# A two-layer attention and feed-forward kernel on one core: a new order of calls on every engine

### What is the reference?

```python
def reference(...):
    x = x + jnp.tanh(g_xattn[0]) * _L0_xattn_ref(_layernorm(x), ctx_1024, Wq, Wk, Wv, Wo, gq, gk)
    x = x + jnp.tanh(g_ffn[0]) * _L0_ffn_ref(_layernorm(x), W_up, W_gate, W_down)
    x = x + jnp.tanh(g_xattn[1]) * _L1_xattn_ref(_layernorm(x), ctx_1024, pos, pos, Wq, Wkv, Wout, bout)
    x = x + jnp.tanh(g_ffn[1]) * _L1_ffn_ref(_layernorm(x), gate_w, w_gate, w_up, w_down)
    return x

def _L0_xattn_ref(x, c, ...):   # 16 heads of 128
    q, k, v = rmsnorm(x @ Wq, gq), rmsnorm(c @ Wk, gk), c @ Wv
    return softmax(q @ k.T / sqrt(128)) @ v @ Wo

def _L0_ffn_ref(x, ...):        # weights rounded to -1, 0, 1 times mean |W|
    return (silu(x @ wu.T) * (x @ wg.T)) @ wd.T

def _L1_xattn_ref(x, c, ...):   # 32 heads of 8, q and k turned by an axial rope
    return softmax(rope(x @ Wq) @ rope(c @ Wk).T / sqrt(8)) @ (c @ Wv) @ Wout + bout

def _L1_ffn_ref(x, ...):        # 8 experts of 176, the best two weighted
    h = silu(x @ w_gate) * (x @ w_up) * w_te
    return h @ w_down
```

### What was edited?

The functions that took flags (`prv`, `old`, `nxt`, `cur`) are split: the first three batches, the loop body, the last batch of the first layer, the crossing and the last experts have a list of calls of their own on every engine, and each list has a new order. No operation is added or left out: the same projections, turns, splits and products are made. Some waits are added where the new order needs them. The lists of the loop body and parts of the others on the tensor engine are shown; those of the other engines are reordered in the same manner. On DVE, for instance, the opening now has `next_norm(1)` and `next_stats(2)` in the middle of batch 0 and `prep(1)` right after `save_pt(0, 1)`, and the loop body has `next_norm(i + 1)` after the second group rather than after the third.

```diff
@@ -308,23 +308,18 @@
             t = GROUPS * b + g
             return min(t, SLOTS - 1) if isinstance(t, int) else t
 
-        def batches(e, step):
-
-
-
-
-            for i in range(3):
-                step(i, i > 0, i > 1, True)
+        def batches(e, opening, step, last_batch):
+
+            opening()
             with e.Fori(3, B - 1) as i:
-                step(i, True, True, True)
-            step(B - 1, True, True, False)
-
-        def steps(e, step):
-
-
-
-            for i in range(1, B + 1):
-                step(i, i < B, i + 1 < B, i + 2 < B, i + 3 < B)
+                step(i)
+            last_batch(B - 1)
+
+        def steps(e, step, last_step):
+
+            for i in range(1, B):
+                step(i, i + 1 < B, i + 2 < B, i + 3 < B)
+            last_step(B)
 
         def load_kv(e, c):
 
...
@@ -342,7 +337,8 @@
                 _, _, s = layer1_chunk(n)
                 done = chunk_in[n]
                 if n <= EX // 2:
-                    e.wait_ge(v_proj, SLOTS - (3, 2, 1, 1, 0)[n])
+                    for used in (q_proj, k_proj, v_proj):
+                        e.wait_ge(used, SLOTS - (3, 2, 1, 1, 0)[n])
                 else:
                     e.wait_ge(w_done, SLOTS - (2, 1)[n - 1 - EX // 2])
...
@@ -691,12 +749,15 @@
 
             def c_ctx(b):
                 if is_step(b, 0):
+                    e.wait_ge(k_proj, SLOTS)
                     e.wait_ge(v_proj, SLOTS)
                 wait_ge(e, qkv_done, b)
                 e.activation(cT[:, 0, :], ctxT[:, b, :], ACT.Copy).then_inc(c_chi, 1)
 
             def c_inputs(b):
                 e.wait_ge(c_turned, b + 1)
+                if is_step(b, 0):
+                    e.wait_ge(q_proj, SLOTS)
                 e.activation(xaT[:, 0, :], turned_bank(b)[:, 0:D], ACT.Copy).then_inc(c_xhi, 1)
 
             def c_save(b):
...
@@ -1625,7 +1956,10 @@
             def project_v(b, g):
                 wait_ge(e, v_saved, GROUPS * b + g)
                 if g == 0:
+                    e.wait_ge(c_lo, b + 1)
                     wait_ge(e, act_done, 2 * (b - 2) + 1)
+                if is_step(b, 0):
+                    e.wait_ge((lo_second, lo_first, lo_second, lo_second)[g], (1, 3, 2, 3)[g])
                 if g == 1:
                     wait_ge(e, act_done, 2 * (b - 2) + 2)
                 if g == 3:
@@ -1699,8 +2033,8 @@
 
                 if is_step(b, 0):
                     e.wait_ge(sign_done, 4)
-                if half == 0 and is_step(b, B - 1):
-                    e.wait_ge(ft_lo, B)
+                if half == 0:
+                    e.wait_ge(ft_lo, b + 1)
                 t = GROUPS * (b + 1 + half) + (3, 0)[half]
                 e.wait_ge(sub_done, min(t, SLOTS) if isinstance(t, int) else t)
                 wait_ge(e, hid_done, 2 * b + half)
...
@@ -1952,137 +2286,285 @@
                 if c == 3:
                     ins.then_inc(dn_done, 1)
 
-            def layer0_step(i, prv, old, nxt):
+            def opening():
+                project_q(0, 0)
+                project_k(0, 0)
+                project_v(0, 0)
+                project_q(0, 1)
+                turn_q(0, 0)
+                turn_k(0, 0)
+                project_k(0, 1)
+                scores(0, 0)
+                project_v(0, 1)
+                project_q(0, 2)
+                turn_q(0, 1)
+                turn_k(0, 1)
+                project_v(0, 2)
+                project_k(0, 2)
+                scores(0, 1)
+                project_v(0, 3)
+                turn_p(0, 0)
+                project_q(0, 3)
+                values(0, 0)
+                turn_q(0, 2)
+                turn_k(0, 2)
+                project_k(0, 3)
+                turn_p(0, 1)
...
+                out_project(2, 0)
+                turn_p(2, 2)
+                turn_k(2, 3)
+
+            def layer0_step(i):
                 project_q(i, 0)
                 project_k(i, 0)
-                if prv:
-                    scores(i - 1, 3)
                 project_v(i, 0)
-                if prv:
-                    values(i - 1, 2)
-                    out_project(i - 1, 1)
+                scores(i - 1, 3)
+                values(i - 1, 2)
+                up(i - 2, 1)
+                gate(i - 2, 1)
+                project_q(i, 1)
                 turn_q(i, 0)
-                if old:
-                    up(i - 2, 1)
                 turn_k(i, 0)
-                if old:
-                    gate(i - 2, 1)
-                sum_weights(i, 0)
-                if old:
-                    turn_hidden(i - 2, 0)
-                if prv:
-                    turn_p(i - 1, 3)
-                project_q(i, 1)
                 project_k(i, 1)
                 project_v(i, 1)
+                turn_p(i - 1, 3)
                 scores(i, 0)
-                if prv:
-                    values(i - 1, 3)
-                    out_project(i - 1, 2)
+                project_v(i, 2)
+                out_project(i - 1, 1)
+                values(i - 1, 3)
+                turn_hidden(i - 2, 0)
+                turn_q(i, 1)
+                project_q(i, 2)
+                project_k(i, 2)
+                turn_p(i, 0)
+                turn_k(i, 1)
+                out_project(i - 1, 2)
+                values(i, 0)
+                scores(i, 1)
+                out_project(i - 1, 3)
+                turn_hidden(i - 2, 1)
+                turn_q(i, 2)
+                project_q(i, 3)
+                ffn_down(i - 2)
+                turn_k(i, 2)
+                turn_p(i, 1)
+                project_k(i, 3)
+                scores(i, 2)
+                values(i, 1)
+                turn_ffn_in(i - 1)
+                project_v(i, 3)
+                out_project(i, 0)
+                prep(i + 1)
+                turn_q(i, 3)
+                up(i - 1, 0)
+                gate(i - 1, 0)
+                turn_k(i, 3)
+                turn_p(i, 2)
+
...
             def between_layers(i):
                 c_project(0)
                 scores(i - 1, 3)
+                turn_hidden(i - 2, 0)
                 values(i - 1, 2)
                 up(i - 2, 1)
-                turn_hidden(i - 2, 0)
                 out_project(i - 1, 1)
-                out_project(i - 1, 2)
+                t1(0)
                 turn_p(i - 1, 3)
+                c_turn(1)
+                gate(i - 2, 1)
                 values(i - 1, 3)
-                gate(i - 2, 1)
-                t1(0)
-                out_project(i - 1, 3)
                 turn_hidden(i - 2, 1)
-                c_turn(1)
                 score_group(0, 0)
                 score_group(0, 1)
                 c_project(1)
                 score_group(0, 2)
                 score_group(0, 3)
-                turn_ffn_in(i - 1)
+                out_project(i - 1, 2)
+                out_project(i - 1, 3)
+                score_group(0, 4)
                 ffn_down(i - 2)
-                score_group(0, 4)
                 score_group(0, 5)
                 score_group(0, 6)
                 score_group(0, 7)
+                turn_ffn_in(i - 1)
+                t1(1)
                 up(i - 1, 0)
...
+            def last_step(i):
+                expert_gate(i - 1, 0)
+                expert_up(i - 1, 0)
+                expert_gate(i - 1, 1)
+                expert_gate(i - 1, 2)
+                expert_up(i - 1, 1)
+                hidden_turn(i - 1, 0)
+                expert_gate(i - 1, 3)
+                expert_up(i - 1, 2)
+                hidden_turn(i - 1, 1)
                 expert_up(i - 1, 3)
                 hidden_turn(i - 1, 2)
-                if cur:
-                    ot2_turn(i)
-                if nxt:
-                    t2(i + 1)
                 down(i - 1, 0)
+                down(i - 1, 1)
                 hidden_turn(i - 1, 3)
-                if cur:
-                    attn_out(i)
-                down(i - 1, 1)
                 down(i - 1, 2)
                 down(i - 1, 3)
-                if cur:
-                    d_turn(i)
```

More of the change, by code:

```diff
@@ L548, in layer0_step, with last_batch, between_layers, layer1_step @@
                 normalise(i, 2)
[L549 to L565, removed]
+            def last_batch(i):
+                rms_q(i, 0)
+                rms_k(i, 0)
+                ln_c(0)
+                normalise(i - 1, 3)
+                rms_q(i, 1)
+                rms_k(i, 1)
+                normalise(i, 0)
+                rms_q(i, 2)
+                rms_k(i, 2)
+                ln_f(i - 1)
+                normalise(i, 1)
+                rms_q(i, 3)
+                rms_k(i, 3)
+                normalise(i, 2)
+            batches(e, opening, layer0_step, last_batch)
+            def between_layers(i):
+                ready_layer1()
+                ln_c(1)
+                normalise(i - 1, 3)
+                ln_f(i - 1)
+                ln_c(2)
+                ln_c(3)
+                add_bias(0)
+                add_bias(1)
+                add_bias(2)
+                add_bias(3)
```

(348 more changed lines are left out.)

714 lines of the change are left out of this document (395 added, 319 removed).

### What does the profiler show before the change?

How to read it: one execution, slowest core, us unless ns; L and a number is a source line. 1 busy time by engine, 2 the same in 40 slices (tenths; PEclk the granted TensorE clock), 3 DMA queues, 4 the chain that set the end, 5 groups by cost and what they waited for, 6 DMA issues and landing times.

```text
span 592.9 us, 11870 instructions
## 1 busy us (share of the span) xinstructions
PE 524.7 (88%) x4206; PEld 446.6 (75%) x4206; DVE 463.9 (78%) x988; ACT 294.3 (50%) x558; POOL 171.5 (29%) x304
## 2 busy tenths in 40 slices
PE   3687879899999999999998878878999999989977
PEld 2476668787888888888887766557887878878776
DVE  2787987887878787878788898789798887967454
ACT  4756535344545445454466544555464454633421
POOL 3685243243434443424343340001212010010010
PEclk9898989899999999999999997699999999999999
DMA  8910200000000000000033130000000000000000
GB/s 271 373 39 1 72 1 0 2 1 2 1 1 0 0 0 0 0 0 0 1 102 100 50 98 0 1 2 1 12 2 10 1 12 10 1 12 2 10 10 9
DMA packets 17069, 17.92 MB, mean 30 GB/s; under 512 B 2816, under 2 KB 14208, under 8 KB 17024
## 3 DMA queue, kind: packets, MB, share of 16 engines
q1 hardware_dynamic: 16592, 16.74, 9.1%
q10 hardware_dynamic: 432, 0.59, 0.3%
HBM read 16.27 MB, written 1.05 MB: 29 GB/s over the span
## 4 chain that ended last, share of the span: by engine, by line
PE 58%; DVE 22%; issue 8%; POOL 6%; ACT 4%; DMA 1%; DVEq 0%; SPq 0%; POOLq 0%; ACTq 0%
PE bank L1583 11%; PE bank L1589 11%; PE bank L1584 9%; PE bank L1585 9%; PE bank L1683 4%; POOL rs L472 4%; PE bank L1870 2%; PE bank L1650 2%; PE bank L1661 2%; DVE Mx L1222 2%; PE bank L1718 2%; PE bank L1840 2%; PE bank L1810 2%; DVE Ks L1076 2%; DVE ss L1044 2%
## 5 line engine op out<-in xcount | busy, mean ns | idle before, releaser
L472 POOL TENSOR_TENSOR rs<-rs,neg_half 128x4 f32<-128x4 f32 x64 | 65.5, 1024 | 5.0
L482 POOL TENSOR_TENSOR Pr<-Pr,rinv 128x512 f32<-128x512 f32 x32 | 34.3, 1071 | 64.2 <-DVE rinv L1091 64.2
L1583 PE MATMUL bank<-W1h,xfT 128*128 128x352 f32 (+1 forms) x128 | 47.0, 367 | 4.4 <-DVE QKT L1326 2.0
L650 ACT ACTIVATE Pr<-Pr 128x512 f32<-128x512 f32 x32 | 20.3, 634 | 60.2 <-DVE Pr L1066 60.2
L1222 DVE TENSOR_REDUCE Mx<-bank 128x4 f32<-128x512 f32 x64 | 43.7, 687 | 8.2 <-PE bank L1840 7.7
L736 ACT ACTIVATE V<-bank 128x512 f32<-128x512 f32 x64 | 38.3, 599 | 19.9 <-PE bank L1853 19.9
L470 POOL TENSOR_TENSOR rs<-ss,p_eps 128x4 f32<-128x4 f32 x64 | 12.8, 201 | 115.6 <-DVE ss L1044 115.6
L1585 PE MATMUL bank<-W1h,xfT 128*128 128x352 f32 (+1 forms) x128 | 41.5, 324 | 0.0
L1584 PE MATMUL bank<-W1l,xfT 128*128 128x352 f32 (+1 forms) x128 | 41.4, 323 | 0.0
L1583 PE MATMUL bank<-W1h,xaT 128*128 128x512 f32 (+1 forms) x80 | 34.8, 435 | 5.7 <-DVE W1l L940 3.7
L1583 PE MATMUL bank<-Woh,OTh 128*128 128x256 f32 x128 | 39.0, 305 | 0.8 <-DVE OTl L1082 0.8
(11 more groups left out here) (216 smaller groups left out, 1671.0 us busy)
## 6 DMA issues: line engine op xcount, KB each, us to landing
W1raw<-in_Wq SPq DMA_DIRECT2D x9, 256.0 KB, 5.7
Woraw<-in_Wo SPq DMA_DIRECT2D x4, 512.0 KB
W1raw<-in_e_gate SPq DMA_DIRECT2D x8, 176.0 KB, 2.5
W1raw<-in_e_up SPq DMA_DIRECT2D x8, 176.0 KB, 3.1
stage<-in_WuT SPq DMA_DIRECT2D x1, 1024.0 KB
stage<-in_WgT SPq DMA_DIRECT2D x1, 1024.0 KB
stage<-in_WdT SPq DMA_DIRECT2D x1, 1024.0 KB
out_x<-X SPq DMA_DIRECT2D x8, 128.0 KB, 1.7
```

Source lines behind the costliest of these rows:

```text
L472: e.tensor_tensor(rs[:, cols], rs[:, cols], neg_half[:, cols], ALU.pow).then_inc(rs_done, 1)
L482: e.tensor_tensor(Pr[:, :, :], Pr[:, :, :], rinv[:, :].unsqueeze(2).to_broadcast([P, HG, P]), ALU.mult).then_inc(norm_done, 1)
L1583: e.matmul(out, lh, rh, start=start, stop=False)
```

### How fast was the old version?

| | |
|---|---|
| time, median of 3 | 594.53 us (592.65 to 594.91) |
| profiled execution | 594.87 us, span 592.9 us |
| granted PE clock, mean | 0.971 |
| PE busy | 524.7 us (88%) |
| DVE busy | 463.9 us (78%) |
| ACT busy | 294.3 us (50%) |
| POOL busy | 171.5 us (29%) |

### What did the forecast say?

The prediction took TensorE to bound the kernel nearly everywhere, to a different degree by stage. Loop 4, opening 7 and crossing 3 us summed to 14 us off, leading to 581 us, between 569 and 595 us.

### Did it help?

Faster: a run takes 6.1% less time than it did.

| | before | after |
|---|---|---|
| time, median | 594.72 us (592.65 to 597.78, 4 runs) | 558.42 us (557.7 to 559.42, 4 runs) |
| ratio | | 0.9389, 95% interval 0.9357 to 0.9422 |
| span of the profiled execution | 592.9 us | 556.1 us |
| PE busy | 524.7 us (88%) | 513.3 us (92%) |
| DVE busy | 463.9 us | 465.6 us |

The page of the kernel after: busy time, share and instructions of each engine, then the 40 slices (13.9 us each).

A forecast was written before the change was run, and what follows sets the result against it.

The forecast's parts named there:

- The loop at 0.8 us for each of five batches, 4 us: In the loop, nearly all the wait is the inputs' split, 1.1 us per batch; 0.8 us off each of five, 4 us.
- The mechanism in the loop: In the loop, turn_q, up and gate would stand between prep(i + 1) and turn_k(i, 3), where few calls stood before.
- The opening at 7 us: In the opening, 7 us of 21 us idle would go, above all one 5.7 us wait, and part of q's waits.
- the one wait of 5.7 us for xn: In the opening, the turn of a normalised input waits once 5.7 us; moving next_norm(1) forward was to reduce this.
- The crossing at 3 us: At the crossing, DVE's maxima would get fewer calls ahead of them, giving 3 us.
- Nothing in the second layer: At the end of the kernel, the last experts were to give nothing; no other second-layer gain was counted.
- The way to a slower time: In the loop, a chain around each group stalls 2.5 us in five batches, opening wins nothing: 607 us; slower, chance 0.12.
- the drawn idle time, 68 us: Over the whole kernel, TensorE's idle time, 68 us (592.9 less 524.7), was all the change could give.

### Why was the prediction wrong in size and right in direction?

**The main cause.** The new lists put independent matmuls where TensorE had waited for the DVE, ACT and POOL results of the same group, in every stage, and moved the calls of the other engines with them. PE's idle time fell by 25.4 us of the 36.8 us of span, with the same instructions. Each stage's list alone gave its part: 12.8 us with the new opening alone, 11.6 us with the new loop body alone, 9.8 us with the last batch and the crossing, 4.7 us with the second layer, 38.9 us in sum, against 36.3 us measured for the whole change.

**The prediction took 14 us off and came to 581 us; 558.4 us were measured.** It took what could be won from a few of the largest waits in the profile's list and nothing from the many short ones; each of its terms was too small.

- *The loop at 0.8 us for each of five batches, 4 us.* The loop gave 2.4 us for each batch (38.8 to 36.4 us), 10.7 us over four batches. The sum took the listed wait for the split of the inputs, 1.1 us for a batch, as nearly all that could be won; even the whole idle time drawn for the four batches was only 5.9 us. The trace of before holds more: a matmul of 256 columns is drawn 0.28 us long although the next starts after 0.117 us, so the drawn end of one matmul covers a gap of up to 0.16 us in front of the next. Taking for each kind of call the shortest distance to its successor that the traces show, the batch from 201.2 to 240.0 us has six to nine gaps of over 0.12 us (the count depends on how finely the kinds are told apart), 2.7 to 3.1 us together, while the drawn idle time is 1.5 us; the new loop has none. This is why PE's busy time in the loop fell from 149.3 to 144.5 us with the same work.
- *The mechanism in the loop: the last turn of q, and two feed-forward projections (up and gate), stand between the call that splits the next inputs and the turn of k, and cover the wait.* In the new loop they do; PE turns q at 192.0 us, does 1.9 us of up and gate, and turns k without a wait. But it was not this one move that brought the gain. With only the turn of k moved behind gate, the listed wait fell from 1.09 to 0.17 us and the batch by 0.34 us. The step from a wait taken away to as much time won failed: the gaps of over 0.12 us, counted as above, rose from six to eight, and 0.6 us came back elsewhere in the batch. Which engine held these other calls back was not tested. The 2.4 us belong to the whole loop body, on all engines at once. How much of it is TensorE's list and how much that of the others is open: the lists depend on each other, and it was not measured apart.
- *The opening at 7 us, above all the one wait of 5.7 us for xn.* Misread. That wait is the start of the program, when PE waits for the first input; after the change it is 5.4 us. In the kernel before it stands ahead of PE's first instruction, which starts at 5.65 us. The gain of the opening, 13.3 us in the trace and 12.8 us with the new opening alone, came from the other waits and in part from the clock; the prediction had counted its idle time up to 60 us only (21 us), and there are 30.2 us up to its end at 123.6 us. Up to the first attention residual PE had waited 9.4 us for the q product, 2.1 us for the split of the inputs and 3.3 us for the normalised weights; after it is 5.7, 0 and 2.3 us, since projections of the next group, and values, now stand ahead of those turns.
- *The crossing at 3 us.* It gave 8.8 us with the last batch, of them 7.5 us of idle time. The sum took only the wait for the maxima, which in the crossing fell from 3.5 to 1.1 us, and left out that a dozen waits of 0.6 to 1.7 us stood beside it.
- *Nothing in the second layer.* It gave 4.0 us in the trace and 4.7 us alone. The prediction looked at the last experts only; there were 16.5 us of idle time in the stage, now 12.6 us.
- *The clock was left out.* Before, it is at 0.93 in the opening and 0.92 in the crossing, after at 0.97 and 0.95. The lower clock comes in stretches at half rate (1.2 in place of 2.4 GHz), five of them in the opening before, and ahead of each of these five PE had been partly idle: busy 2.5 to 3.0 of 5 us. With matmuls whose results nobody uses put into the waits of the opening, the mean clock of a run rose from 0.967 (23 runs) to 0.978 (12 runs). What the clock costs is read from 23 runs of the unchanged kernel: mean clock from 0.960 to 0.980, and a time that follows it with 0.44 us for each us of (1 - clock) x span (0.49 in 13 runs on another chip). That product fell from about 20 us (0.966) to about 9 us (0.984), so the clock accounts for some 5 of the 36 us, an estimate that takes this slope as a cause. By this estimate it is a by-product, not the main cause. The run with the added matmuls can't confirm the size: by the slope its clock is worth 2.7 us, and it measured 1.1 us less by the ratio, with an interval from 2.7 us less to 0.4 us more.

"TensorE: Matmul & The Clock Gate" of the Trainium skill, section "What's actually happening", says that the throttled state is the default and that activity releases it. The mean clock with the added matmuls agrees with the second half (0.967 to 0.978); the first can't be seen here, since no trace has a record of the clock before 13 us. The same page, section "HAM oscillation — how this bites in real kernels", puts the penalty at the throttled time times one half, that is (1 - clock) x span here; this case shows 0.44 of it. A likely reason, which no run shows, is that work at half rate partly falls into time in which PE would have waited anyway. The measurement decides.

**What was right.** That TensorE bounds the kernel by stages, that its waits are what can be won, and the direction. The way to a slower time was not taken: the chain of square, sum, power, product and turn made no new stall in the loop, though DVE is busy 31.4 of 36.4 us there. That the drawn idle time, 68 us, is all that could be won did not hold: 11.4 of the 36.8 us came out of drawn busy time, 4.8 us of them from the hidden gaps of the loop; hidden gaps and clock are not told apart in the rest.

### What carries over to other kernels?

Where an in-order engine is the limit, count what can be won from start-to-start distances against the shortest ones of the same call, not from the list of waits or the busy share. "Trainium Kernel Development and Optimization" of the Trainium skill, section "Best Practices", also warns against judging distance to the limit by matmul busy time; here a loop drawn as 96% busy (149.3 of 155.2 us) gave 7%, while the busy share of the weight loads left more room: 84% before and 91% after.

In this staggered schedule it paid to reorder a whole stage at a time, on all engines: closing the loop's largest wait by one move gave 0.3 us for a batch where the whole list gave 2.4 us. Before a wait is put into the sum, look where in the span it stands: here the longest one was the program's first, and the new order left it as it was (5.7 and 5.4 us).

Before a difference in clock between two traces is put down to the change, look at the traces of other kernels that share that stage: here the same opening had 0.92 to 1.00 from 25 to 81 us.

### What did the runs show that was not expected?

- The same program with the same order scattered by 5.4 us (592.51 to 597.87 us), nearly all of it with the mean granted clock (correlation 0.95 over 23 runs). Traces of the old opening differ by up to 2.7 us at the same event with no difference in its code: the longest, 123.6 us, has five stretches of 3.4 us at half rate, the shortest, 120.9 us, has two. A gain of 2 us in such a stage needs many runs.
- The four stages' gains added up, to within the scatter of the runs (38.9 us by the medians, 32.7 us by the ratios, 36.3 us together), although the stages overlap by two batches in flight.
